# Who splits the keys' weights, and when the moments and the later masks are made, in a gated cross-attention kernel

### What is the reference?

```python
# x = x + tanh(g_xattn) * attention(layernorm(x), ctx)
q = (query @ Wq).reshape(nb, q_len, H, D).transpose(0, 2, 1, 3)    # H = 32, D = 128
k = (key @ Wk).reshape(nb, q_len, KVH, D).transpose(0, 2, 1, 3)    # KVH = 8
v = (value @ Wv).reshape(nb, q_len, KVH, D).transpose(0, 2, 1, 3)
q = q * cos + _rotate_half(q) * sin
k = k * cos + _rotate_half(k) * sin
scores = jnp.einsum('bhqd,bhkd->bhqk', q, k) / jnp.sqrt(jnp.float32(D))
scores = jnp.where(mask == 0, jnp.float32(-1000000000.0), scores)
attn = jax.nn.softmax(scores, axis=-1)
x = jnp.einsum('bhqk,bhkd->bhqd', attn, v)
return x.transpose(0, 2, 1, 3).reshape(nb, q_len, H * D) @ Wo
# x = x + tanh(g_ffn) * ffn(layernorm(x)): 64 experts of rank 8, the 16 best are gated
```

### What does the change do?

VectorE makes the low part of the keys' half of the first weights (`wkv_lo[:, 0]`), GpSimd that of the values' half, behind its second gather of rotary rows. Those rows are gathered to `q_rot`. Masks 1 to 3 are loaded behind the context pieces into the last three tiles of `resid`, and made into biases at the end of the second tick; the tokens that belong into those tiles are loaded later, in two parts. `moments(1)` moves behind the query rotations, and `normalise(1, 0)` and `(1, 1)` into the first tick. The first load of `wo` no longer waits for the biases.

```diff
--- before.py
+++ after.py
@@ -139,7 +139,7 @@
         y_ps = [bank("y_ps0"), bank("y_ps1")]
 
         x_landed = [sem(f"x_landed{i}") for i in range(2 * GROUPS)]
-        x_rest_landed = sem("x_rest_landed")
+        x_rest_landed = [sem("x_rest_landed0"), sem("x_rest_landed1")]
         piece_landed = [sem(f"piece_landed{j}") for j in range(PIECES)]
         mask_landed = [sem(f"mask_landed{i}") for i in range(HALVES * GROUPS)]
         pos_landed = sem("pos_landed")
@@ -154,6 +154,7 @@
 
         wkv_hi_ready = sem("wkv_hi_ready")
         wkv_lo_ready = sem("wkv_lo_ready")
+        first_keys_ready = sem("first_keys_ready")
         wq_hi_ready = [sem("wq_hi_ready0"), sem("wq_hi_ready1")]
         wq_lo_ready = [sem("wq_lo_ready0"), sem("wq_lo_ready1")]
         wo_hi_ready = [sem("wo_hi_ready0"), sem("wo_hi_ready1")]
@@ -231,18 +232,21 @@
         k_rot_v, prob_t_v = k_rot[:, :], prob_t[:, :]
         v_tok_v = v_tok[:, :, :].rearrange("p t d -> p (t d)")
         straight_v = straight[:, :, :].rearrange("p s n -> p (s n)")
+        q_rot_v = q_rot[:, :, :].rearrange("p s n -> p (s n)")
 
 
         piece_raw = [[raw[:, 1, :], raw[:, 2, :], raw[:, 1, :], raw[:, 2, :]]] + [
             [raw[:, 2, :], raw[:, 2, :], raw[:, 0, :], raw[:, 1, :]]] * 2
 
-        mask_raw = [o.bitcast(I32) for o in (soft_v, prob_t_v, raw[:, 0, 0:GROUP], raw[:, 0, GROUP:2 * GROUP])]
+
+        mask_raw = [o.bitcast(I32) for o in (soft_v, resid[:, 2 * TILES - 3, :], resid[:, 2 * TILES - 2, :],
+                                             resid[:, 2 * TILES - 1, :])]
 
 
         first_wq = [k_rot_v, v_tok_v]
 
 
-        trig_place = [[straight_v, raw[:, 0, :]], [raw[:, 2, :], raw[:, 2, :]]]
+        trig_place = [[straight_v, q_rot_v], [raw[:, 2, :], raw[:, 2, :]]]
         trig_ps = [[(y_ps[0], y_ps[1])] * 2, [(attn_ps[0], attn_ps[1])] * 2]
 
         attn_v = [a[:, :].rearrange("p (t h q) -> p t h q", t=GT, h=2) for a in attn_ps]
@@ -372,6 +376,10 @@
             def load_wkv(g):
                 sp.dma_start(raw[:, 0, :], wkv[bass.ds(g * P, P), :]).then_inc(wkv_landed, 16)
 
+            def load_later_tokens(i):
+                tiles = slice(TILES + i * GT, TILES + (i + 1) * GT)
+                sp.dma_start(resid[:, tiles, :], x[:, tiles, :]).then_inc(x_rest_landed[i], 16)
+
             def move_probs(m, s):
 
                 sp.wait_ge(probs_blocked, moves(m, s))
@@ -400,6 +408,10 @@
                 sp.wait_ge(wo_lo_ready[1], it + 1)
                 load_wq(0, g_next)
                 move_values(it, 1)
+                if first and not restart:
+
+                    sp.wait_ge(bias_ready, HALVES * GROUPS)
+                    load_later_tokens(1)
                 if not first:
                     move_probs(m, 2)
                 sp.wait_ge(wkv_lo_ready, it + 2)
@@ -462,19 +474,19 @@
             load_mask(0)
             load_tokens(1)
             load_first_wq(1)
-            load_mask(1)
             sp.wait_ge(piece_lo_ready, 1)
             load_piece(0, 2)
             sp.wait_ge(piece_lo_ready, 2)
             load_piece(0, 3)
-            sp.wait_ge(trig_turned, GROUPS)
-            for part in range(GROUPS, HALVES * GROUPS):
+            for part in range(1, HALVES * GROUPS):
                 load_mask(part)
-            sp.wait_ge(bias_ready, HALVES * GROUPS)
+
+            sp.wait_ge(wkv_lo_ready, 1)
+            sp.wait_ge(first_keys_ready, 1)
             load_wo(0, 0)
             sp.wait_ge(piece_lo_ready, 3)
             load_wo(1, 0)
-            sp.dma_start(resid[:, TILES:2 * TILES, :], x[:, TILES:2 * TILES, :]).then_inc(x_rest_landed, 16)
+            load_later_tokens(0)
             sp.wait_ge(piece_lo_ready, PIECES)
             for half in range(HALVES):
                 iteration(half, half * KVH, 1)
@@ -495,6 +507,10 @@
 
             def wkv_part(n):
                 weights_lo(flat(wkv_lo), raw[:, 0, :], flat(wkv_hi), wkv_hi_ready, wkv_lo_ready, n)
+
+            def first_context_part(kv, ready):
+                weights_lo(flat3(wkv_lo[:, kv]), raw[:, 0, kv * EC * D:(kv + 1) * EC * D], flat3(wkv_hi[:, kv]),
+                           wkv_hi_ready, ready, 1)
 
             def wq_part(pair, n):
                 weights_lo(flat3(wq_lo[:, pair]), raw[:, 1 + pair, :], flat3(wq_hi[:, pair]),
@@ -582,14 +598,14 @@
             pool.wait_ge(pos_step, POS_STEPS)
             gather(0, 0)
             inverse_root(0)
-            wkv_part(1)
-            pool.wait_ge(wkv_lo_ready, 1)
             gather(0, 1)
+
+            first_context_part(1, wkv_lo_ready)
             pool.wait_ge(trig_ready, 2)
             times_sin("K0", 0, opening=True)
-            inverse_root(1)
             times_sin("Q0a", 0, opening=True)
             times_sin("Q0b", 0, opening=True)
+            inverse_root(1)
             pool.wait_ge(trig_ready, 4)
             for half in range(HALVES):
                 if half == 1:
@@ -806,8 +822,8 @@
             turned_hi(0, 3)
             fill_tables(0, 0)
             swap("K0", 0, opening=True)
+            swap("Q0a", 0, opening=True)
             weights_hi(flat3(wq_hi[:, 1]), first_wq[1], wq_landed[1], wq_hi_ready[1], 1)
-            swap("Q0a", 0, opening=True)
             swap("Q0b", 0, opening=True)
             fill_tables(0, 1)
             u, _, _ = place("V0", True)
@@ -851,7 +867,7 @@
             def group_stats(j):
                 dve.wait_ge(var_ready, j)
                 if GROUPS <= j < 4:
-                    dve.wait_ge(x_rest_landed, 16)
+                    dve.wait_ge(x_rest_landed[j - GROUPS], 16)
                 elif j >= 4:
                     dve.wait_ge(y_added, [KVH * TILES, KVH * TILES, NIT * TILES - GT, NIT * TILES][j - 4])
                 for t in range(GT):
@@ -1051,6 +1067,9 @@
                     dve.wait_ge(max_done, tick0 + (s + 1))
                     nc.vector.tensor_tensor(soft[:, :, :], soft[:, :, :], per_row(row_max[:, :], S),
                                             ALU.subtract).then_inc(shift_done, 1)
+                    if start and s == 0:
+                        normalise(1, 0)
+                        normalise(1, 1)
                     if s > 0:
                         outputs_lo(it, s - 1)
                     elif not start:
@@ -1111,8 +1130,8 @@
                             token_lo(turning[0], turning[1])
                             token_lo(turning[0], turning[1] + 1)
                         add_output(done_half, done_it, done_g, 3)
-                    if start and s == 0:
-                        for part in range(GROUPS, HALVES * GROUPS):
+                    if start and s == 1:
+                        for part in range(1, HALVES * GROUPS):
                             make_bias(part)
                         dve.wait_ge(bias_ready, HALVES * GROUPS)
                     if first and pair == 1:
@@ -1134,6 +1153,9 @@
             nc.vector.tensor_scalar(pos_u[:, :], pos_f[:, :], 0.0, float(MAX_POS - 1), ALU.max, ALU.min).then_inc(pos_step, 1)
             group_stats(0)
             moments(0)
+            dve.wait_ge(wkv_hi_ready, 1)
+            nc.vector.tensor_tensor(flat3(wkv_lo[:, 0]), raw[:, 0, 0:EC * D], flat3(wkv_hi[:, 0]).bitcast(F32),
+                                    ALU.subtract).then_inc(first_keys_ready, 1)
             dve.wait_ge(tanh_ready, 1)
             nc.vector.tensor_scalar(gate_gain[:, 2:3], gate_gain[:, 1:2], FFN_SCALE, None, ALU.mult).then_inc(gain_ready, 1)
             normalise(0, 0)
@@ -1150,23 +1172,22 @@
             nc.vector.tensor_tensor(flat3(wq_lo[:, 0]), first_wq[0], flat3(wq_hi[:, 0]).bitcast(F32),
                                     ALU.subtract).then_inc(wq_lo_ready[0], 1)
             group_stats(1)
-            moments(1)
             dve.wait_ge(trig_ready, 2)
             times_cos("K0", 0, opening=True)
             dve.wait_ge(wq_lo_ready[0], 1)
             add_rotated("K0", 0, opening=True)
-            make_bias(0)
             times_cos("Q0a", 0, opening=True)
-            add_rotated("Q0a", 0, opening=True)
             dve.wait_ge(wq_hi_ready[1], 1)
             nc.vector.tensor_tensor(flat3(wq_lo[:, 1]), first_wq[1], flat3(wq_hi[:, 1]).bitcast(F32),
                                     ALU.subtract).then_inc(wq_lo_ready[1], 1)
+
+            dve.wait_ge(trig_turned, GROUPS)
+            add_rotated("Q0a", 0, opening=True)
             times_cos("Q0b", 0, opening=True)
             add_rotated("Q0b", 0, opening=True)
-            normalise(1, 0)
-            normalise(1, 1)
-            make_bias(1)
-            dve.wait_ge(bias_ready, GROUPS)
+            make_bias(0)
+            moments(1)
+            dve.wait_ge(bias_ready, 1)
             dve.wait_ge(trig_ready, 4)
             for half in range(HALVES):
                 if half == 1:
@@ -1287,7 +1308,10 @@
             def project_context(name, it, half, fresh=False, opening=False, aside={}):
                 u, _, g = place(name, opening)
                 pe.wait_ge(wkv_hi_ready, it + 1)
```

(5 more changed lines are left out.)

### Where does the old version spend its time?

How to read it: one execution, slowest core, us unless ns; L and a number is a source line. 1 busy time by engine, 2 the same in 40 slices (tenths; PEclk the granted TensorE clock), 3 DMA queues, 4 the chain that set the end, 5 groups by cost and what they waited for, 6 DMA issues and landing times.

```text
span 1180.2 us, 22173 instructions
## 1 busy us (share of the span) xinstructions
PE 1156.9 (98%) x7604; PEld 951.5 (81%) x7604; DVE 891.1 (76%) x1693; ACT 439.0 (37%) x692; POOL 468.6 (40%) x278
## 2 busy tenths in 40 slices
PE   5999999999999999999999999999999999999998
PEld 4788888888888888888888888888888888887787
DVE  7878778777778777778778777777777777688763
ACT  4543334333333434354443434243433334532220
POOL 5552535344344424376354424253443434421000
PEclk9999999999999999999999999999999999999999
DMA  8421222222222222222212222222222222110011
GB/s 252 155 68 33 74 57 56 55 69 54 70 55 53 58 51 70 67 83 77 74 41 54 58 51 70 56 71 58 56 54 68 55 70 55 44 40 4 36 38 70
DMA packets 157018, 76.05 MB, mean 64 GB/s; under 512 B 140080, under 2 KB 140208, under 8 KB 156848
## 3 DMA queue, kind: packets, MB, share of 16 engines
q1 hardware_dynamic: 121152, 68.84, 20.6%
q10 hardware_dynamic: 35056, 4.55, 2.3%
q0 software_dynamic: 768, 2.10, 0.6%
HBM read 55.69 MB, written 4.19 MB: 51 GB/s over the span
## 4 chain that ended last, share of the span: by engine, by line
PE 87%; DVE 4%; SPq 3%; POOL 2%; issue 2%; ACT 1%; DMA 1%; ACTq 0%; DVEq 0%; POOLq 0%
PE proj_ps L1244 15%; PE proj_ps L1246 14%; PE proj_ps L1245 14%; PE y_ps L1244 10%; PE y_ps L1245 10%; PE y_ps L1246 10%; PE soft_ps L1436 5%; PE attn_ps L1517 5%; SPq L384 1%; SPq L357 1%; PE attn_ps L1260 1%; POOL swapped L532 1%; DMA resid<-x_dram 1%; DVE stats L860 1%; POOL c_lo L494 0%
## 5 line engine op out<-in xcount | busy, mean ns | idle before, releaser
L532 POOL TENSOR_TENSOR swapped<-swapped,sin_t 128x512 f32<-128x512 f32 x160 | 234.5, 1466 | 528.5 <-ACT swapped L672 528.4
L1244 PE MATMUL proj_ps<-x_hi,wq_hi 128*128 128x512 f32 x512 | 207.4, 405 | 0.6 <-issue 0.3
L1244 PE MATMUL y_ps<-wo_hi,o_hi 128*128 128x512 f32 x512 | 200.4, 391 | 0.2 <-DVE resid L958 0.2
L1246 PE MATMUL proj_ps<-x_hi,wq_lo 128*128 128x512 f32 x512 | 200.3, 391 | 0.0
L1245 PE MATMUL proj_ps<-x_lo,wq_hi 128*128 128x512 f32 x512 | 199.5, 390 | 0.0
L1246 PE MATMUL y_ps<-wo_hi,o_lo 128*128 128x512 f32 x512 | 199.3, 389 | 0.0
L1245 PE MATMUL y_ps<-wo_lo,o_hi 128*128 128x512 f32 x512 | 199.2, 389 | 0.0
L787 ACT CAST o_hi<-attn_ps 128x512 fp32r<-128x512 f32 x128 | 68.7, 589 | 296.5 <-PE attn_ps L1517 296.5
L958 DVE SCALAR_TENSOR_TENSOR resid<-y_ps,gate_gain,resid 128x512 f32<-128x512 f32 x128 | 95.3, 745 | 73.3 <-PE y_ps L1246 73.3
L671 ACT COPY swapped<-proj_ps 64x512 f32<-64x512 f32 x160 | 93.4, 584 | 140.5 <-PE proj_ps L1246 136.4
L925 DVE TENSOR_TENSOR q_rot<-proj_ps,swapped 128x512 f32<-128x512 f32 x128 | 88.4, 690 | 43.9 <-DVE proj_ps L909 25.0
(11 more groups left out here) (140 smaller groups left out, 1853.8 us busy)
## 6 DMA issues: line engine op xcount, KB each, us to landing
raw<-wo_dram SPq DMA_DIRECT2D x32, 512.0 KB, 3.4
raw<-wq_dram SPq DMA_DIRECT2D x30, 512.0 KB, 3.3
raw<-wkv_dram SPq DMA_DIRECT2D x15, 512.0 KB, 3.4
v_tok<-straight SPq DMA_DIRECT2D x372, 16.0 KB
prob_t<-straight SPq DMA_DIRECT2D x336, 16.0 KB, 1.8
raw<-ctx_t_dram SPq DMA_DIRECT2D x8, 512.0 KB, 6.3
out_dram<-q_rot SPq DMA_DIRECT2D x16, 256.0 KB, 2.0
prob_t<-straight ACTq DMA_DIRECT2D x240, 16.0 KB, 1.9
```

What stands on the lines that cost most here:

```text
L532: nc.gpsimd.tensor_tensor(swapped[:, u % 2, :], swapped[:, u % 2, :], sin_t[:, g * GROUP:(g + 1) * GROUP], ALU.mult).then_inc(sin_done, 1)
L1244: nc.tensor.matmul(ps, l_hi, r_hi, start=begin and i == 0, stop=False)
L1246: done = nc.tensor.matmul(ps, l_lo, r_hi, start=False, stop=end and i == len(parts) - 1)
```

### What were the times without the change?

| | |
|---|---|
| median of the timed runs | 1180.82 us |
| the profiled execution's own time / its span | 1182.11 / 1180.2 us |
| TensorE (PE) busy | 1156.9 us, 98% |
| VectorE (DVE) busy | 891.1 us, 76% |
| GpSimd (POOL) busy | 468.6 us, 40% |
| ScalarE (ACT) busy | 439.0 us, 37% |
| granted TensorE clock, mean | 1.000 |
| TensorE's longest wait, for the first normalised tile | 14.0 us |

### What happened to the run time?

Change in run time: -0.15%.

The changed kernel takes 1179.28 us (median of 20 runs, 1178.62 to 1180.24), the kernel before 1180.91 us (median of 20, 1180.27 to 1182.15). The ratio is 0.9985 with a 95% interval of 0.9979 to 0.9991, so 1.63 us by the medians, a small gain that is clear of noise and smaller than 0.2%. The profiled executions have spans of 1180.2 us before and 1177.5 us after; the former is one of the kernel's slower executions (its own time was 1182.11 us), so their difference of 2.7 us overstates the gain.

A forecast was written before the change was run, and what follows sets the result against it. TensorE was taken to set the time, with only idle time near the start to win: 3.3 us (1.7 + 1.4 + 0.2) - 1.1 + 0.2 = 2.4 us gained, so 1178.4 us, range 1176.8 to 1180.1 us, 8 times in 10.

The forecast's parts named there:

- The first transpose 2.0 us earlier, of which 1.7 us survive: Opening: gathers replace GpSimd's split beside the first normalisations; transpose 2.0 us earlier, 1.7 kept because ScalarE's second context cast stays.
- The idle time before the first scores, 1.43 us, counted whole: TensorE's idle time from 30 to 35 us: moments no longer delay the rotations, so all 1.43 us are won.
- Three biases in the second tick cost 1.1 us on the way to the third tick's softmax: Second tick, VectorE: three mask biases ahead of the third group's statistics become a new TensorE wait of 1.1 us.
- The prediction's way to a slower kernel: Second tick: each bias takes 1.35 us beside GpSimd's work, three cost 4.05, the start gives only 1.7; 1183.2 us.
- 0.2 us more for the two biases gone from the first tick: First tick: the biases no longer made there add 0.2 us to the gain.

The follow-up runs named there:

- the change once more: The changed kernel, unaltered, timed again beside the kernel before on another chip: 1179.34 us, ratio 0.9986 to the kernel before.

### Why the prediction had direction and range right and the gain 0.8 us too large

The prediction was 1178.4 us, a gain of 2.4 us, with a range of 1176.8 to 1180.1 us. Measured were 1179.28 us and a gain of 1.63 us, and in a second series 1.76 us. The direction and the range held. A gain of over 0.2% had been given a chance of 0.51, a time within 0.2% one of 0.41; the ratio of 0.9985 is the latter.

**The main cause.** The kernel is faster because its opening reaches the first scores 3.29 us earlier (33.29 to 30.00 us); the three ticks behind them give 1.21 us of it back. 1.65 us come from GpSimd's split of the first weights, the subtraction that makes their low parts. Before, it ran for 2.33 us just as VectorE began the first normalisations, which took 3.03 us instead of 1.00 us for the pair. With the whole split put back on GpSimd the pair took 3.03 us again, the first scores came 1.56 us later once a later load is taken off, and the kernel took 1180.86 us beside 1181.32 us for the kernel before, so that no gain clear of noise was left. Nearly all of the rest of the 3.29 us comes from VectorE's queue ahead of the first scores, which shrank from 10.91 us (22.33 to 33.24 us) to 9.27 us (20.56 to 29.83 us).

**The two engines exclude each other there, they do not share.** In the trace after, VectorE's split of the first query weights (18.51 us) started inside GpSimd's of 18.24 to 19.54 us and took 2.12 us, against 1.22 us before; it ended 1.09 us behind GpSimd's end, so nearly all of its own 1.22 us still lay behind that end. It also works the other way round: GpSimd's root started at 10.16 us inside VectorE's split of 9.99 to 10.67 us and took 1.42 instead of 1.05 us. The Trainium skill, in "SBUF — State Buffer", section "Who interferes with whom", says that VectorE and GpSimd have one pair of ports in common, that whoever issues first holds it for the whole instruction, and that two kinds of VectorE instruction can contend for it: a `tensor_scalar`, as the normalisation is one, and an instruction with two SBUF inputs beside a GpSimd instruction that reads SBUF, as the splits are. These cases agree that they exclude each other: normalisation 3.03 against 1.00 us, `wq_lo` 2.12 against 1.22 us, root 1.42 against 1.05 us. That the first to issue keeps the ports does not show in the starts of two other traces. With moments and first bias back, VectorE's split of the context started at 17.14 us, 0.43 us ahead of GpSimd's of 17.57 to 18.84 us, and it was VectorE's that took 2.80 instead of 1.21 us. With two biases a tick later, a normalisation started at 17.56 us, 0.40 us ahead of GpSimd's split, and took 1.97 instead of 0.55 us. In both, GpSimd's split took its usual 1.27 to 1.28 us. The recorded starts on GpSimd are rough, so these two cases leave the order open and don't refute it.

**The first transpose 2.0 us earlier, of which 1.7 us survive.** The size that survives came out (1.65 us at the transpose, 1.78 us at the first query projection), the reason did not, and that the size fits is in part luck. The prediction held back 0.3 us for ScalarE's cast of the second context piece. That cast ended at 13.49 us, about when TensorE's first transposed tile was there for ScalarE, and held nothing up. At the transpose, 0.37 us were lost to VectorE's own split of the keys' half, which stretches the inverse root beside it. Behind the transpose a gain and a loss that the prediction does not have cancel each other. These are rows of TensorE, VectorE and GpSimd, first before, then after:

```profile
18.69 0.63 PE L1246 MATMUL proj_ps<-c_hi,wkv_lo 128*128 128x512 f32 x1
20.00 0.39 PE L1245 MATMUL proj_ps<-c_lo,wkv_hi 128*128 128x512 f32 x1
21.20 1.22 DVE L1150 TENSOR_TENSOR wq_lo<-k_rot,wq_hi 128x1024 fp32r<-128x1024 f32 x1
22.51 0.47 PE L1244 MATMUL proj_ps<-x_hi,wq_hi 128*128 128x512 f32 x1 [0.34 <-issue]
```
```profile
14.90 0.63 PE L1267 MATMUL proj_ps<-c_hi,wkv_lo 128*128 128x512 f32 x1
16.13 0.39 PE L1266 MATMUL proj_ps<-c_lo,wkv_hi 128*128 128x512 f32 x1
18.24 1.30 POOL L506 TENSOR_TENSOR wkv_lo<-raw,wkv_hi 128x512 fp32r<-128x512 f32 x1
18.51 2.12 DVE L1172 TENSOR_TENSOR wq_lo<-k_rot,wq_hi 128x1024 fp32r<-128x1024 f32 x1
20.73 0.47 PE L1265 MATMUL proj_ps<-x_hi,wq_hi 128*128 128x512 f32 x1 [0.70 <-issue]
```

TensorE idled until its first transposes and then ran at about half of its later rate, to about 19.6 us before and 15.6 us after. VectorE, which waits for TensorE's transposed tiles, therefore reached the split of the first query weights (`wq_lo`) 2.69 us earlier. There it met GpSimd's split of the values' half and took 0.90 us longer, so it ended 1.79 us earlier, and the query projection waits for that split. In the three traces where the two splits met (the change, the change once more, moments back), VectorE's ended 1.09 us behind GpSimd's each time, although it had started at 18.51, 19.08 and 18.81 us, and the first query projection came 8.42 us behind the first transpose. So in these traces the new place of the values' half sets the first query projection. A kernel with only that half elsewhere was not run.

With the split of the keys' half moved behind the normalisations the root took 1.05 us and the transposes began at 11.74 us, but the first scores did not come earlier (30.29 us) and the kernel took 1179.38 us beside 1179.34 us for the change. The split of the keys' half then lies between the normalisations and the context's split, which starts no sooner than before. In that trace TensorE also kept to its lower rate until about 18.2 us, so how much of the loss behind the context's split is the edit's stays open.

**The idle time before the first scores, 1.43 us, counted whole.** Right in size: TensorE is busy for all of 30 to 35 us. The prediction gave it to the moments leaving the way (the small operations that make mean and variance of a group's statistics). The runs give it to moments and first bias together. With the moments alone back the first scores stayed at 30.00 us, as VectorE has 1.53 us of idle time in that stretch with the change. With both back its stretch grew by 2.27 us and TensorE waited 2.10 us. The bias alone was not put back.

**Three biases in the second tick cost 1.1 us on the way to the third tick's softmax.** Right: they took 1.10 us, and from the second scores to the fourth tick's softmax it takes 36.04 instead of 34.95 us, 1.09 us more. With two of them moved to the end of the third tick that distance was 35.47 us. The wait shows in two places, 0.65 us for the low part of the attention outputs (o_lo) and 0.41 us for the output sums (resid). The prediction's way to a slower kernel, that each bias takes 1.35 us beside GpSimd's work, did not come, as GpSimd ran nothing from 57.6 to 66.6 us.

**The step that failed: 0.2 us more for the two biases gone from the first tick.** The step was a term of the sum, and nothing of it arrived; from the first scores to the second it takes 11.72 us after and 11.60 us before. VectorE did start the second tick's softmax 0.65 us sooner behind the scores (1.20 against 1.85 us). Then the subtraction of the row maximum, which reads two SBUF tensors, met GpSimd's split of the last two context pieces and took 2.07 instead of 1.48 us:

```profile
43.49 5.22 POOL L506 TENSOR_TENSOR c_lo<-raw,c_hi 128x1024 fp32r<-128x1024 f32 x2 [2.66 <-ACT c_hi L647]
...
44.37 2.07 DVE L1068 TENSOR_TENSOR soft<-soft,row_max 128x512 f32<-128x512 f32 x1
46.36 1.28 DVE L982 TENSOR_TENSOR o_lo<-attn_ps,o_hi 128x512 fp32r<-128x512 f32 x2
```

These are rows of both engines' timelines after. The low parts of the outputs begin 4.64 us behind the second tick's scores, before 4.69 us. VectorE arrived sooner only to wait longer.

**What is left.** The sum expected 2.4 us. In the two traces the opening's gain is 3.29 - 0.12 - 1.09 = 2.08 us, and the timed gain is 1.63 and 1.76 us. The failed step explains 0.3 us of the 0.8 us; the remaining 0.3 to 0.45 us between traces and timed runs weren't located. From the fourth tick's softmax to the end the profiled executions took 1099.2 to 1100.4 us without a difference in the code, and the start varies with the loads and with the moment of TensorE's full rate, so one trace of each kernel can't settle it.

### What carries over to other kernels?

A small instruction that opens a pipeline is worth more than its busy time: look at what the other engine on the same memory ports starts beside it, and put a DMA issue or nothing there. Then look at what the moved piece meets in its new place: here it was VectorE's next split, on TensorE's path. An engine's time saved just before it meets such a neighbour is not saved, as it then waits for the neighbour's end. When work is moved out of a crowded stage, price it where it lands: TensorE had no slack behind the third tick's softmax, so 1.10 us of biases cost 1.09 us, and idle time of VectorE lay one tick further.

### What did the runs show of the hardware beyond that?

GpSimd's gathers (DMA issues of 1.1 to 1.9 us each) did not slow VectorE in the trace after: the normalisation pair at 11.62 us took 1.00 us with one beside it, and a single one at 15.71 us took 0.55 us. There is one exception in the other traces: with the keys' half behind the normalisations, a single one at 15.37 us took 0.74 us beside a gather. A bias of 128x512 costs 0.42 us alone and 1.35 us where GpSimd's multiplication of 1.27 us ran beside it.

TensorE started at a lower rate in every trace: matmuls of 128x512 began 0.43 us apart at first and 0.23 us apart later. The change of rate came 3.3 us behind the first transpose in the trace after, 5.6 us before, 6.5 us with the keys' half behind the normalisations and 9.4 us with two biases a tick later. What sets that moment stays open here.

The landing of the second context piece moved ScalarE's cast of it from 11.83 to 14.34 us between executions of kernels that load alike up to there. Where the cast came at 14.34 us, VectorE waited 1.28 us for ScalarE and then fell into GpSimd's split, and the first scores came at 33.15 us; with the whole split back on GpSimd a cast at 14.03 us cost no wait beyond the usual 0.30 us. TensorE's full rate also came last in that trace, at about 22.6 us, and one trace does not part the two. As far as these traces show, the earlier start has used up the slack that hid such landings. On one chip the kernels with the early start spread over 4.0 to 4.7 us in ten runs each (the kernel before over 2.4 us in 31), on another the change itself over 1.0 us; what makes the chips differ stays open, and the changed kernel itself was not run on the first.
